# Turning the second half's normalised tiles by DMA instead of by TensorE

**Trace summary.** The page is one execution under the profiler, slowest core; times in us unless marked ns, Lnnn a source line. Parts: engine busy times, 40 slices in busy tenths (PEclk is TensorE's granted clock), DMA queues, the critical chain, the costliest instruction groups (busy, mean ns, idle before and its releaser), DMA issues.

```text
span 2337.3 us, 44760 instructions; the slowest of 8 cores (2327.9 to 2337.3 us)
## 1 busy us (share of the span) xinstructions
PE 2274.1 (97%) x14398; PEld 1351.3 (58%) x14480; DVE 1405.1 (60%) x2324; ACT 889.6 (38%) x1723; POOL 412.1 (18%) x755
## 2 busy tenths in 40 slices
PE   7999999999999999999999999999999999999999
PEld 3444446666666666665444444566666666666654
DVE  5367875555667555557554788755565765555553
ACT  5787423333333333333437863233333323333310
POOL 2021321111111111110011214111111111111110
PEclk9999999999999999999999999999999999999999
DMA  7368676767675767677973568465656665756585
GB/s 155 59 89 132 111 125 79 95 89 94 89 96 80 95 89 93 86 96 142 200 124 62 95 123 150 87 99 83 100 83 99 88 91 78 104 80 103 75 155 133
DMA packets 121900, 239.95 MB, mean 103 GB/s; under 512 B 13520, under 2 KB 13648, under 8 KB 121168
## 3 DMA queue, kind: packets, MB, share of 16 engines
q0 software_dynamic: 100800, 195.08, 59.3%
q1 hardware_dynamic: 20880, 42.03, 7.4%
HBM read 415.32 MB, written 16.78 MB: 185 GB/s over the span
## 4 chain that ended last, share of the span: by engine, by line
PE 89%; DVE 4%; issue 3%; DMA 3%; ACT 1%; DVEq 0%; ACTq 0%; POOL 0%; SPq 0%; POOLq 0%
PE pZ L1265 28%; PE pX L1265 18%; PE pY L1265 16%; PE pu L1035 9%; PE pu L994 5%; PE pX L1273 4%; PE pG L1087 3%; PE pZ L1273 2%; PE pG L1096 1%; DMA w2b<-w2t 1%; DMA xin<-x 1%; PE pY L1273 1%; PE pH L1189 1%; DMA ring<-w3t 0%; PE pG L1189 0%
## 5 line engine op out<-in xcount | busy, mean ns | idle before, releaser
L1265 PE MATMUL pY<-e,aslot 128*128 128x342 bf16 x1536 | 253.9, 308 | 4.7 <-DVE e L1711 2.7
L842 POOL DMA_DIRECT2D aslot<-h2t x256 | 135.1, 528 | 621.1 <-PE pX L1265 270.1
L1265 PE MATMUL pZ<-r1q,aslot 128*128 128x342 bf16 x1536 | 239.0, 307 | 4.7 <-DVE pZ L1838 2.3
L1265 PE MATMUL pZ<-e,aslot 128*128 128x342 bf16 x1536 | 243.4, 308 | 0.0
L842 POOL DMA_DIRECT2D aslot<-h1t x256 | 135.7, 530 | 610.5 <-PE pX L1265 333.4
L1265 PE MATMUL pZ<-r0q,aslot 128*128 128x342 bf16 x1536 | 239.1, 307 | 1.9 <-DVE aslot L1755 1.1
L1265 PEld LDWEIGHTS pY<-e,aslot 128*128 128x128 bf16 x1536 | 147.8, 98 | 82.2 <-issue 11.0
L1265 PEld LDWEIGHTS pZ<-r1q,aslot 128*128 128x128 bf16 x1536 | 147.2, 97 | 82.8 <-issue 9.7
L1265 PEld LDWEIGHTS pZ<-r0q,aslot 128*128 128x128 bf16 x1536 | 147.8, 97 | 78.0 <-issue 3.7
L1265 PEld LDWEIGHTS pZ<-e,aslot 128*128 128x128 bf16 x1536 | 148.8, 98 | 74.4 <-issue 1.2
L1265 PE MATMUL pX<-r0q,aslot 128*128 128x342 bf16 x1024 | 169.6, 308 | 1.9 <-ACT s L2345 1.9
(11 more groups left out here) (231 smaller groups left out, 3684.5 us busy)
## 6 DMA issues: line engine op xcount, KB each, us to landing
aslot<-h1t POOLq DMA_DIRECT2D x256, 256.0 KB, 6.4
aslot<-h2t POOLq DMA_DIRECT2D x256, 256.0 KB, 6.3
w1b<-w1t POOLq DMA_DIRECT2D x64, 256.0 KB, 5.7
w2b<-w2t POOLq DMA_DIRECT2D x64, 256.0 KB, 6.6
ring<-w3t POOLq DMA_DIRECT2D x32, 512.0 KB, 10.0
xin<-x SPq DMA_DIRECT2D x16, 512.0 KB, 10.0
xf_t<-xf SPq DMA_DIRECT2D x32, 256.0 KB, 8.2
res<-xf_t SPq DMA_DIRECT2D x32, 256.0 KB, 6.4
```

Source lines behind the costliest of these rows:

```text
L842: gp.dma_start(out=aslot[s_][:, :], in_=layer_w[st][c + N_PAIR * (int(name[1]) - 1), :, k0:k0 + NQ, :].rearrange("p c o -> p (c o)")).then ...
L1265: op = pe.matmul(bank[:, 0:THIRD], w[:, kc * 128:(kc + 1) * 128], b[:, kc, :], start=((name == "16" or name == "8" and g in FIRST) and kc ...
```

**Old kernel.**

| | us |
|---|---|
| median of 3 runs | 2339.73 (2336.99 to 2521.75) |
| profiled execution | 2339.16 |
| its span, slowest core | 2337.3 (cores 2327.9 to 2337.3) |
| TensorE matmul busy | 2274.1 (97%) |
| VectorE busy | 1405.1 (60%) |
| ScalarE busy | 889.6 (38%) |
| GpSimd busy | 412.1 (18%) |
| first half's last layer | 1080.2 to 1190.1 |
| x tile loads (512 KB), median to landing | 10.0 |

**Computes.**

```python
xn = layernorm(x)                              # per token over 1024 features
# attention branch: a second layernorm with gamma and beta, then its projections
y  = layernorm(xn) * gamma + beta
q, k, v, a = y @ Wq, y @ Wk, y @ Wv, sigmoid(y @ Wa + ba)
S_t = a_t * S_{t-1} + k_t v_t^T ;  o_t = S_t^T q_t          # 8 heads of 64, k normalised
attn = o @ Wo + xn
# feed-forward branch, hidden width 4096
h = silu(xn @ w1.T * s1) * (xn @ w2.T * s2)
h = gelu(h @ h1.T * hs1)
h = gelu(h @ h2.T * hs2)
out = x + attn + h @ w3.T * s3
```

**Modification.** The second half's tiles are no longer turned by TensorE. SP issues two transposing DMAs per tile, one from the scaled tile into `xn` and one from the twice scaled tile into `xn2`, once VectorE has scaled it. The copies back on VectorE and ScalarE go, and gamma and beta are applied in place by ScalarE, one activation of 128x1024 in each of the first eight slots of the second half's gate stage. The first half's tiles are turned as before.

```diff
+                def turn(tt):
+                    g = NT128 + tt
+                    if h == 0:
+                        sp.wait_ge(ve_sc, g + 1)
+                        sp.dma_start(out=tile_cols(xn, tt), in_=xn_tl(g), transpose=True).then_inc(xt_ld[tt % 2], 16)
+                        sp.wait_ge(ve_ln, g + 1)
+                        sp.dma_start(out=tile_cols(xn2, tt), in_=ln2_tl(g), transpose=True).then_inc(x2_ld[tt % 2], 16)
...
                 load_res(0)
+                turn(0)
                 next_x(2)
                 load_res(1)
+                turn(1)
                 next_x(3)
                 for c in range(N_P):
-
+                    if c == N_P - 1:
+                        turn(6)
+                        turn(7)
...
                     if c < 2:
+                        turn(2 + 2 * c)
                         next_x(4 + 2 * c)
                         load_res(c + 2)
+                        turn(3 + 2 * c)
                         next_x(5 + 2 * c)
...
 # VectorE: scaling a tile waits for the DMA that read its buffer, not for TensorE
-                    ve.wait_ge(pe_tx, g - 1)
+                    ve.wait_ge(xt_ld[g % 2], 16 * ((g - NT128) // 2))
...
-                    ve.wait_ge(pe_t2, g - 1)
+                    ve.wait_ge(x2_ld[g % 2], 16 * ((g - NT128) // 2))
...
-            def xn_back(g):
-                ve.wait_ge(pe_tx, g + 1)
-                ve.tensor_copy(tile_cols(xn, g % NT128), pT_xn[ln_bank(g)][:, :]).then_inc(ve_xe, 1)
...
 # TensorE: no turn() between the last layer's products
-            def turn(h, n):
-                tt = ln_tile_at(h, n, LN_TURN)
-                if tt is not None:
-                    turn_xn(NT128 + tt)
-                    turn_x2(NT128 + tt)
...
 # TensorE, ahead of the second half
-                    pe.wait_ge(ve_xe, NT128)
+                    input_turned(pe, xt_ld)
...
 # TensorE, first projection
-                                pe.wait_ge(ac_x2, NT128 * h + 4 * (ti + 1))
+                                pe.wait_ge(ac_x2, NT128 + NDC if h else 4 * (ti + 1))
...
 # ScalarE, gate stage
+            def xn2_affine(dc):
+                if dc == 0:
+                    input_turned(ac, x2_ld)
+                t = xn2[:, dc * TH:(dc + 1) * TH]
+                ac.activation(t, t, AF.Identity, bias=bet[:, dc:dc + 1], scale=gam[:, dc:dc + 1]).then_inc(ac_x2, 1)
...
+                    if h and k < NDC:
+                        xn2_affine(k)
```

More of the change, by code:

```diff
@@ L311 @@
         ("a", 2), ("a", 3), ("k", 2), ("k", 3), ("q", 2), ("q", 3)]
-LN_STATS, LN_SCALE, LN_TURN, LN_BACK, LN_EVERY = 1, 2, 3, 4, 3
+LN_STATS, LN_SCALE, LN_EVERY = 1, 2, 3
 CONSTS = (("ban", NIC), ("gam", NDC), ("bet", NDC), ("s1c", NHC), ("s2c", NHC), ("hs1c", NHC),
@@ L366, in build_program @@
         pe_t2 = sem("pe_t2")
-        ve_xe = sem("ve_xe")
+        xt_ld = sems("xt_ld", 2)
+        x2_ld = sems("x2_ld", 2)
         ac_xe = sem("ac_xe")
@@ L584, in build_program @@
             pZ = [ps(f"pZ{i}", [128, 512], F32, c) for i in range(2)]
-            pT_xn.append(ps("pT_xn3", [128, 1024], BF16, c))
-            pT_x2.append(ps("pT_x23", [128, 1024], BF16, c))
         kr = cinv
@@ L686, in ln2_tl @@
             return xn_tile[g][:, :] if g < NT128 else ln2_tile[g % 2][:, :]
-        def ln_bank(g):
-            return g % 2 if g < NT128 else 2
         def ln_tile_at(h, n, step):
@@ L694, in ln_tile_at, with input_turned @@
             return tt if h == 0 and r == 0 and 0 <= tt < NT128 else None
+        def input_turned(eng, lds):
+            for ld in lds:
+                eng.wait_ge(ld, 16 * (NT128 // 2))
         def q_made(h):
@@ L820, in add_xn @@
                 if h:
-                    gp.wait_ge(ve_xe, NT128)
+                    input_turned(gp, xt_ld)
                 else:
@@ L938, in turn_xn @@
                 pe.wait_ge(ve_sc, g + 1)
-                if g > NT128:
-                    pe.wait_ge(ve_xe, g - NT128)
-                elif 2 <= g < NT128:
+                if g >= 2:
                     pe.wait_ge(ac_xe, g - 1)
                 for dc in range(NDC):
-                    op = pe.transpose(pT_xn[ln_bank(g)][:, dc * 128:(dc + 1) * 128],
+                    op = pe.transpose(pT_xn[g % 2][:, dc * 128:(dc + 1) * 128],
                                       xn_tl(g)[:, dc * 128:(dc + 1) * 128], ident_b[:, :])
@@ L950, in turn_x2 @@
                 pe.wait_ge(ve_ln, g + 1)
-                if g >= NT128:
-                    pe.wait_ge(ac_x2, g)
-                elif g >= 2:
+                if g >= 2:
                     pe.wait_ge(ac_x2, g - 1)
                 for dc in range(NDC):
-                    op = pe.transpose(pT_x2[ln_bank(g)][:, dc * 128:(dc + 1) * 128],
+                    op = pe.transpose(pT_x2[g % 2][:, dc * 128:(dc + 1) * 128],
                                       ln2_tl(g)[:, dc * 128:(dc + 1) * 128], ident_b[:, :])
@@ L1299, in layers @@
                     product(g, X, RA11, "B11", True)
-                    turn(h, 7 * c)
                     pe.wait_ge(ve_s1, g + 1)
@@ L1303, in layers @@
                     product(g, Z, RS1, "T1", True)
-                    turn(h, 7 * c + 1)
                     pe.wait_ge(ac_sv, 3 * g + 1)
@@ L1308, in layers @@
                     product(g, X, RA11, "T2", False)
-                    turn(h, 7 * c + 2)
                     loaded(g, RA12)
@@ L1313, in layers @@
                     product(g, Y, RA12, "B21", False)
-                    turn(h, 7 * c + 3)
                     pe.wait_ge(ac_sv, 3 * g + 3)
@@ L1318, in layers @@
                     product(g, X, RA21, "T3", False)
-                    turn(h, 7 * c + 4)
                     pe.wait_ge(ve_s4, g + 1)
                     product(g, Z, RA12, "B22", False)
-                    turn(h, 7 * c + 5)
                     pe.wait_ge(ve_c, 2 * g + 1)
@@ L1326, in layers @@
                     product(g, X, RA22, "T4", False)
-                    turn(h, 7 * c + 6)
             pe.wait_ge(gp_const, 4)
@@ L1455, in x_sum @@
                         (x_block(1, 1), x_block(0, 1)), (x_block(1, 0), t[1]))[n]
+                if h and n == 0:
+                    input_turned(ve, xt_ld)
                 if n in (1, 3):
@@ L1488, in ln_ahead @@
                     ln_scale2(NT128 + tt)
-                tt = ln_tile_at(h, n, LN_BACK)
-                if tt is not None:
-                    xn_back(NT128 + tt)
             def slots(h):
@@ L2145, in xn_back0 @@
                 ac.wait_ge(pe_tx, g + 1)
-                ac.copy(tile_cols(xn, g), pT_xn[ln_bank(g)][:, :]).then_inc(ac_xe, 1)
+                ac.copy(tile_cols(xn, g), pT_xn[g % 2][:, :]).then_inc(ac_xe, 1)
             def xn2_back(g):
@@ L2151, in xn2_back @@
                     t0 = dc * TH + g % NT128 * 128
-                    op = ac.activation(xn2[:, t0:t0 + 128], pT_x2[ln_bank(g)][:, dc * 128:(dc + 1) * 128],
+                    op = ac.activation(xn2[:, t0:t0 + 128], pT_x2[g % 2][:, dc * 128:(dc + 1) * 128],
                                        AF.Identity, bias=bet[:, dc:dc + 1], scale=gam[:, dc:dc + 1])
                 op.then_inc(ac_x2, 1)
+            def xn2_affine(dc):
[3 more added lines that the diff above has]
+                ac.activation(t, t, AF.Identity, bias=bet[:, dc:dc + 1], scale=gam[:, dc:dc + 1]).then_inc(ac_x2, 1)
             def silu(h, k):
@@ L2225, in ln_ahead @@
             def ln_ahead(h, n):
-                tt = ln_tile_at(h, n, LN_TURN)
-                if tt is not None:
-                    xn2_back(NT128 + tt)
                 tt = ln_tile_at(h, n, LN_STATS)
```

**After the run.** Run time went up by 1.6%.

The changed kernel ran 1.0163 times as long as the kernel before, with a 95% interval from 1.0130 to 1.0195. Its runs took 2368.22 to 2385.5 us, beside 2336.86 to 2339.73 us before. (Its median over all runs, 2425.69 us, includes three runs in which a whole die ran at a lower clock; they are left out of the ratio.) The forecast was 2338 us, from 2327 to 2372 us.

A forecast was written before the change was run, and what follows sets the result against it. TensorE was taken to set the pace in the first half's last layer. From 2339.7 us, 7.5 us saved on transposes and 6 us lost to later x loads gave 2338 us, range 2327 to 2372.

The forecast's parts named there:

- What TensorE would save: First half's last layer: sixteen groups of eight transposes leave TensorE, eight pairs costing 7.2 to 8 us on the path.
- a stretch of equal length: Second half's last layer, no tiles to turn: TensorE read as 109.02 us busy, compared with 104.85 of 109.90 in the first.
- What a transpose adds to the queue: SP's queue, ahead of loads of tiles 4 and 6: 2 to 4 us per transpose, each load 4 to 8 us later.
- The path was the one forecast: First half's last layer: late x loads delay VectorE's weight sums; TensorE loses about 2 us at three or four places, 6 to 8.
- The saving spent in any case: Whole kernel: 7.5 us saved on TensorE against 6 us lost to later x loads, giving 2338 us from 2339.7.
- The way to slower: SP's queue: sixteen times 1024 packets at 140 ns, 143 us of all engines, some 80 exposed, 2420 us; over 2% slower: 0.12.
- 15 us of room for the last turned tile: End of first half's last layer: last turned tile scaled at about 1175 us, wanted at 1189.95, so 15 us are there.
- ScalarE's eight activations in place: Second half's first slots of 3.45 us: eight activations of about 1 us on ScalarE, 41% busy, cost nothing.

**Why the prediction was wrong.**

**Cause.** The kernel became 1.6% slower (2368 to 2386 us from 2337 to 2340) because transposing DMAs and the last layer's weight loads, on the same DMA engines at the same time, slow each other: SP stayed up to 22.0 us at one of them, 66 to 96 us at the sixteen together, and the x tile loads behind them came late. VectorE works in order and waited 20 to 62 us for those tiles, with the sums that TensorE needed behind it. TensorE waited 14 to 52 us in the stage, where it had waited 1.5 to 4.3. With the weight stream alone taken away, SP stayed 1.2 to 2.9 us at each transpose, TensorE waited about 2 us, and the kernel took 2330 to 2335 us. With plain copies of the same 256-byte rows in place of the transposes, the weight stream kept, it took 2347 to 2357 us in five of six runs: some 12 us of the loss belong to small packets, some 26 us to the transposing.

**What TensorE would save: right.** The forecast was 7 to 8 us for sixteen groups of transposes. In the run without the weight stream, where no new wait stands, the stage is 98.4 to 100.8 us long and was 105.6 to 109.4. With the weight stream kept and plain copies of 2048-byte rows for the transposes, the stage less TensorE's waits is 97.3 to 99.8 us and was 104.1 to 105.1, 5 to 8 us less by core. One reading beside it was loose: the second half's last layer was called a stretch of equal length, 109.9 us, but from its first product to TensorE's last the layer takes 96.6 to 97.1 us there; the stretch took in 13 us of the layer ahead of it.

**What a transpose adds to the queue: the step that failed.** The forecast gave each transposing DMA 2 to 4 us and each x load 4 to 8 us more, and looked at the loads of tiles 4 and 6. Alone, a transpose did land in 3 us. But the loads of all six tiles from 2 to 7 have a pair of transposes directly ahead, and the longest hold stood ahead of tile 3. In the stage as it is, 256 KB took 11.7 and 8.7 us in the median on the slowest core and up to 37.4 us, and SP could not go on to the next load meanwhile (22.0 us at one transpose, 20.7 us at a pair ahead of the load of tile 6). The 2 to 4 us had no row behind them, although the DMA engines had been read as 90% busy and a 512 KB load beside the weights as 7.2 to 18.3 us. The path was the one forecast (transpose, x load, VectorE, weight sums, TensorE), and the term on it was mis-sized: for TensorE's loss 6 to 8 us were forecast, and its waits grew from 1.5 - 4.3 us to 14 - 52 us. The spread counts too, as the slowest of eight cores sets the time: the stage took 114.3 us on one core and 152.7 us on another.

The Trainium skill's page "Advanced Engine Details and Errata", section "X-Bar Transpose (TRN2)", says that TRN2 transpose DMAs are as fast as regular ones. In the median the trace agrees even beside the weight stream: by core and line a transpose landed after 6.6 to 12.2 us and a plain copy of the same rows after 8.9 to 11.9. In the slowest cases and in the kernel's time it does not: 37.4 us beside 25.7, and 1.6% lost beside 0.5%, so under this load the measurement decides against it.

**Order or sharing.** With the x loads issued from ScalarE's queue, x tiles were on time, yet the kernel took 2396 to 2403 us: VectorE waited 39 to 75 us for the transposes to leave its two tile buffers. So a better place for the x loads alone does not mend it. In a stretch with weight packets SP's queue moved 798 packets in 15 us, in one without them 4810 in 11 us. The Trainium skill's page "DMA: Bandwidth & Descriptors", section "Queues, rings and completion order", says that each DMA engine takes turns between its queues, packet by packet. No run here tests that rule, and turns alone do not give the slump, as the weights would then go on: in 11 us of the 22 us transpose all queues moved 0.43 MB, 39 GB/s, where the stage had 176 GB/s before, and 149 weight packets over all cores took more than 3 us in the changed kernel, beside 3 before and 1 with plain copies. Why a transpose and the weight stream slow each other stays open.

**The saving spent in any case: right by size.** The sum put 7.5 us saved against 6 us lost. With plain copies of 2048-byte rows in place of the transposes, which is the change with cheap DMAs, the kernel took as long as before (ratio 0.9992, 0.9972 to 1.0011), and TensorE's waits had grown by about 4 to 6 us. That the loss came out near 6 us is in part luck, as the forecast made it of 2 to 4 us at each transpose and these copies held SP 0.6 us each.

**The way to slower, named but mis-priced.** The forecast's other side was 1024 packets for each transpose, at 140 ns each, 143 us of all sixteen engines, and 2420 us. The count was right (16896 more packets, 1056 each). The price was not: the queue's share rose from 7.4% of 2337 us to 9.0% of 2374 us, that is 41 us of sixteen engines and 39 ns a packet. Time was not lost as a sum over many equal packets, but in a few slumps: in the slowest core's two long TensorE stalls the DMA engines were counted fully busy (shares 1.11 and 1.17) and moved 167 and 142 GB/s. The range ended at 2372 us and the runs lie around that and above it.

**The rest.** The forecast's 15 us of room for the last turned tile sufficed in the changed kernel: TensorE waited for none. ScalarE's eight activations in place cost nothing: from the first gate product of the second half to its last layer six of eight cores took 1044.4 to 1044.9 us, and 1046.1 to 1046.9 before. A term left out was the clock: after each long stall the granted clock was below 1.00 (0.62 in the first 5.8 us after one, 0.72 in the first 5.2 us after the other), and sixteen matmuls took 5.78 and 5.01 us where 3.62 is usual, 3.6 us on the slowest core.

**What to carry to other kernels.**

Work moved from an engine to DMA is priced by what is in flight in that stretch, not by bytes: where the DMA engines are 90% busy, look for the load that an in-order engine waits for and ask what the new DMAs put in front of it, in its queue and on its engines. A transposing DMA of many small packets belongs in a stretch without a heavy weight stream, and its source buffers have to be deep enough for its slowest landing and not for its median (8.7 us and 37.4 us here); deeper buffers were not tried. To learn whether an order or a shared resource is to blame, move the victim to another queue and take the other traffic away; only the second brought the time back.

**What was not expected of the hardware.**

- SP stayed at a transposing DMA for 1.2 to 2.9 us where the weight stream was away and for up to 22.0 us where it was not (29.7 us with the x loads on ScalarE's queue), so that everything behind it in SP's program waited.
- Transposing packets and plain ones of 256 bytes both took 18 ns in the median, but 39 to 108 of 16384 transposing ones by core took over 1 us beside the weight stream, and none of the plain ones. The weight packets were slowed with them, up to 6.1 us for 4 KB, where 3.4 us was the longest before. Why was not found.
- With a third queue it got worse: with 3 MB of x loads moved from SP's queue to ScalarE's, SP's time at the transposes grew from 66 - 96 to 83 - 121 us.
- From the second half's first gate product to its last layer six of eight cores took some 2 us less than before, also with plain copies in place of the transposes; no run isolates why.
